# Layer outputs written d-innermost by ScalarE, two neighbour sums per tile, one s buffer, and the x rows written earlier

## The diff under test

ScalarE evicts layer 0 in two activations: the 64 hidden lines to a buffer `hidden` of their own (which the DMA to y_rows reads), and the 64 direct lines to `direct0`, one half on partitions 0 to 63 and the other on 64 to 127, with the columns in the order (b, d) in place of (d, b). Layer 1 goes to `direct1`, both halves of a tile in one row of 2,048 columns (b, 16 d). VectorE sums each once per tile (`sum0`, `sum1`), both within the even layer 1; the even half's sums of layer 0 are moved to the other partitions once at the end and added. s_tiles has one buffer in place of two, and reads the second copy of x. TensorE's transposes, ScalarE's copies and the DMA writes of x run one turn earlier: those of tile i + 2 come after the even layer 0 within tile i (before: those of tile i + 1 after the odd layer 0 of tile i). SyncE's addresses are worked out ahead of its waits.

```diff
...
         emb = [sb(f"emb{n}", [P, XD]) for n in range(EMBS)]
 
         x_stage = sb("x_stage", [P, PIECES, P])
-        x_tiles = sb("x_tiles", [P0, NX, COLS])
-        s_tiles = sb("s_tiles", [P, HALVES, RX, COLS])
+        head_tiles = sb("x_tiles", [P, NX, COLS])
+        x_tiles = head_tiles[0:P0]
+        s_tiles = sb("s_tiles", [P, RX, COLS])
         t_tiles = sb("t_tiles", [P, HALVES, RY, COLS])
         unit_ring = sb("unit_ring", [P, NUNIT, 2, COLS])
         high_ring = sb("high_ring", [P, NSPLIT, 2, COLS], F32R)
         low_ring = sb("low_ring", [P, NSPLIT, 2, COLS], F32R)
 
-        l0_out = sb("l0_out", [P, DH + 1, P])
-        l1_out = sb("l1_out", [P, DH + 1, P])
-        l0_cols = l0_out[:, 0:DH, :].rearrange("p d b -> p (d b)")
-        l1_cols = l1_out[:, 0:DH, :].rearrange("p d b -> p (d b)")
+        hidden = sb("hidden", [H1, COLS])
+        direct0 = sb("direct0", [P, COLS])
+        direct1 = sb("direct1", [P, HALVES, COLS])
         w0_sb = sb("w0_sb", [P0, len(PLAIN0), OUT])
@@ -197,6 +199,7 @@
 
         feat_a = sb("feat_a", [P, B])
         feat_b = sb("feat_b", [P, B])
+        direct0_sums = sb("direct0_sums", [P, B])
         wt3_sb = sb("wt3_sb", [P, M2])
         bt1_sb = sb("bt1_sb", [P, M1])
         w0_split_in = w0_split_in.rearrange("p (o n c) -> p o n c", o=2, c=OUT)
-        w1_split_in = l1_cols[:, 0:len(SPLIT1) * OUT]
+        w1_split_in = direct1[:, 0, 0:len(SPLIT1) * OUT]
         w1_split_in = w1_split_in.rearrange("p (n c) -> p n c", c=OUT)
 
 
 
-        wt1_sb = s_tiles[:, 0, 0, :].rearrange("p (a c) -> p a c", c=HID1)
-        wt2_sb = s_tiles[:, 0, 1, :].rearrange("p (a c) -> p a c", c=HID2)
+        wt1_sb = head_tiles[:, 0, :].rearrange("p (a c) -> p a c", c=HID1)
+        wt2_sb = head_tiles[:, 1, :].rearrange("p (a c) -> p a c", c=HID2)
         h1_sb = unit_ring[:, 0].rearrange("p n (q c) -> p (n q) c", c=BANK)
         h2_sb = unit_ring[:, 1].rearrange("p b (m c) -> p b m c", c=BANK)
...
             rows = x_dram[i]
-            return bass.AP(rows.tensor, rows.offset + k * (D * P) + h * COLS,
+            return bass.AP(rows.tensor, rows.offset + (F + k) * (D * P) + h * COLS,
                            [[0, UY], [RX * D * P, VX], [1, COLS]])
 
...
             def load_x(i, h, last_use=None):
                 written = i * (16 * X_WRITES) + 16 * X_WRITES
+                views = [x_view(i, h, j) for j in range(NX)]
                 if last_use is not None:
 
                     sp.wait_ge(units_formed, last_use)
                 sp.wait_ge(x_written, written)
                 for j in (2, 0, 1, 4, 3):
-                    sp.dma_start(x_tiles[:, j, :], x_view(i, h, j)).then_inc(x_loaded[j], 16)
-
-            def load_s(i, h, turn=None):
+                    sp.dma_start(x_tiles[:, j, :], views[j]).then_inc(x_loaded[j], 16)
+
+            def load_s(i, h, done=None, turn=None):
+                views = [s_view(i, h, k) for k in range(RX)]
                 for k in range(RX):
                     if turn is not None:
 
-                        sp.wait_ge(units_formed, turn.units + 2 * (k + 1))
-                    sp.dma_start(s_tiles[:, h, k, :], s_view(i, h, k)).then_inc(s_loaded[h][k], 16)
+                        sp.wait_ge(units_formed, before(done, turn).units + 2 * (k + 1))
+                    sp.dma_start(s_tiles[:, k, :], views[k]).then_inc(s_loaded[k], 16)
 
             def write_y(i, h):
-                sp.wait_ge(l0_evacuated, 2 * i + h + 1)
-                sp.dma_start(y_dram[i, h], l0_cols[0:H1, :]).then_inc(y_written[h], 16)
+                to = y_dram[i, h]
+                sp.wait_ge(hidden_ready, 2 * i + h + 1)
+                sp.dma_start(to, hidden[:]).then_inc(y_written[h], 16)
 
             def load_t(i, h):
+                views = [t_view(i, h, j) for j in range(RY)]
                 sp.wait_ge(y_written[h], 16 * (i + 1))
                 for j in range(RY):
-                    sp.dma_start(t_tiles[:, h, j, :], t_view(i, h, j)).then_inc(t_loaded[h][j], 16)
+                    sp.dma_start(t_tiles[:, h, j, :], views[j]).then_inc(t_loaded[h][j], 16)
 
 
             write_x(0)
@@ -356,22 +367,31 @@
             load_x(0, 1, C0.units)
             write_y(0, 0)
             load_t(0, 0)
-            load_s(0, 1)
+            write_x(1)
+            load_x(1, 0, before(0, L1_EVEN).units)
             write_y(0, 1)
             load_t(0, 1)
-            with sp.Fori(0, TILES - 1) as i:
-                write_x(i + 1)
-                load_x(i + 1, 0, before(i, L1_EVEN).units)
-
-                load_s(i + 1, 0, before(i, L1_EVEN))
+            load_s(0, 1, 0, L1_EVEN)
+
+            def tile(i, next_rows):
+
                 write_y(i + 1, 0)
                 load_t(i + 1, 0)
+                if next_rows:
+                    write_x(i + 2)
                 load_x(i + 1, 1, before(i, L1_ODD).units)
-                load_s(i + 1, 1, before(i, L1_ODD))
+                load_s(i + 1, 0, i, L1_ODD)
                 write_y(i + 1, 1)
                 load_t(i + 1, 1)
-
-            sp.wait_ge(units_formed, before(TILES - 1, L1_LAST).units)
+                if next_rows:
+                    load_x(i + 2, 0, before(i + 1, L1_EVEN).units)
+                load_s(i + 1, 1, i + 1, L1_EVEN)
+
...
-            def tile(i, next_rows, next_gathered, count):
-
+            def layer0_odd(i):
                 pe.wait_ge(l0_evacuated, i * HALVES + 1)
                 layer0(i, L0_ODD)
 
-                pe.wait_ge(x_staged, i + 1)
-                pe.wait_ge(next_gathered, count)
-                transpose_x(next_rows)
+            def layer1_even(i):
                 pe.wait_ge(l1_evacuated, i * HALVES + 1)
                 layer1(i, L1_EVEN)
+
+            def layer0_even(i):
                 pe.wait_ge(l0_evacuated, i * HALVES + 2)
                 layer0(i, L0_EVEN)
+
+            def layer1_odd(i, turn=L1_ODD):
                 pe.wait_ge(l1_evacuated, i * HALVES + 2)
-                layer1(i, L1_ODD)
-
-            tile(0, emb[1], gathered[1], 16 * F)
-            with pe.Fori(0, (TILES - EMBS) // EMBS) as turn:
+                layer1(i, turn)
+
+            def next_x(i, n, count):
+                pe.wait_ge(x_staged, i)
+                pe.wait_ge(gathered[n], count)
+                transpose_x(emb[n])
+
+            layer0_odd(0)
+            next_x(1, 1, 16 * F)
+            layer1_even(0)
+            layer0_even(0)
+            next_x(2, 0, 2 * (16 * F))
+            layer1_odd(0)
+            with pe.Fori(0, (TILES - EMBS) // EMBS - 1) as turn:
                 for n in range(EMBS):
-                    tile(turn * EMBS + (n + 1), emb[n], gathered[n], (turn + 2) * (16 * F))
+                    i = turn * EMBS + (n + 1)
+                    layer0_odd(i)
+                    layer1_even(i)
+                    layer0_even(i)
+                    next_x(i + 2, (n + 3) % EMBS, (turn + (n + 3) // EMBS + 1) * (16 * F))
+                    layer1_odd(i)
+            for i in range(TILES - 3, TILES - 1):
+                layer0_odd(i)
+                layer1_even(i)
+                layer0_even(i)
+                if i + 2 < TILES:
+                    next_x(i + 2, (i + 2) % EMBS, ((i + 2) // EMBS + 1) * (16 * F))
+                layer1_odd(i)
             i = TILES - 1
-            pe.wait_ge(l0_evacuated, i * HALVES + 1)
-            layer0(i, L0_ODD)
-            pe.wait_ge(l1_evacuated, i * HALVES + 1)
-            layer1(i, L1_EVEN)
-            pe.wait_ge(l1_evacuated, i * HALVES + 2)
-            layer1(i, L1_LAST)
+            layer0_odd(i)
+            layer1_even(i)
+            layer1_odd(i, L1_LAST)
 
             def three_passes(out, high, low, moving_high, moving_low, first, last):
@@ -577,15 +617,31 @@
             def highs1(i, turn, which):
                 highs(STEPS1, P, i, turn, which)
 
-            def evacuate0(i, turn):
-
+            def evacuate0(i, turn, tile, h):
+
+                if not (isinstance(tile, int) and tile == 0):
+                    if h == 0:
+                        act.wait_ge(y_written[1], tile * 16)
+                    else:
+                        act.wait_ge(y_written[0], (tile + 1) * 16)
+                elif h == 1:
+                    act.wait_ge(y_written[0], 16)
                 act.wait_ge(splits_used, before(i, turn).splits + C0.splits)
-                nc.scalar.activation(l0_cols, ps_0[:], ACT.Relu, bias=b0_sb[:]).then_inc(l0_evacuated, 1)
-
-            def evacuate1(i, turn):
+                nc.scalar.activation(hidden[:], ps_0[0:H1, :], ACT.Relu, bias=b0_sb[0:H1]).then_inc(hidden_ready, 1)
+                if h == 0 and not (isinstance(tile, int) and tile == 0):
+
+                    act.wait_ge(sums0, tile * LEVELS0)
+                nc.scalar.activation(direct0[h * H1:(h + 1) * H1, :].rearrange("p (b d) -> p d b", d=DH), ps_0[H1:P, :].rearrange("p (d b) -> p d b", d=DH),
+                                     ACT.Relu, bias=b0_sb[H1:P]).then_inc(l0_evacuated, 1)
+
```

(188 more changed lines are left out.)

2 lines of the change are left out of this document (removed).

## What the kernel has to compute

```python
B, F, D = 2048, 39, 16
e = stack([tbl_f[ids[:, f]] for f in range(39)], axis=1)       # (B, 39, 16), fp32

def cin_layer(h, h0, W, b):
    z = einsum('bhd,bmd->bhmd', h, h0).reshape(B, -1, D)
    return relu(einsum('oc,bcd->bod', W, z) + b[None, :, None])

y0 = cin_layer(e, e, W0, b0)                 # W0 (128, 39*39)
hidden, direct0 = y0[:, :64], y0[:, 64:]
direct1 = cin_layer(hidden, e, W1, b1)       # W1 (128, 64*39)
z = concatenate([direct0, direct1], axis=1).sum(axis=-1)       # sum over d
h = concatenate([z, dense_ctx], axis=1)
h = relu(h @ W_top1 + b_top1)
h = relu(h @ W_top2 + b_top2)
y = h @ W_top3
```

## The kernel as it stood

| what | before |
|---|---|
| time, median of 3 runs | 1587.52 us (1583.36 to 1589.44) |
| time of the profiled execution | 1585.52 us |
| span of the profiled execution | 1583.7 us |
| TensorE matmul busy | 1468.9 us, 93%, 4,320 instructions, 4,112 of them in the 16 tiles |
| VectorE busy | 1430.1 us, 90% |
| ScalarE busy | 394.1 us, 25% |
| GpSimd busy | 1158.2 us, 73% |
| the 64 sums over d on VectorE | 61.1 + 34.1 + 33.9 = 129.1 us |
| TensorE instructions before 200 us | 298 |
| the last layer's eviction | ends near 1528 us |
| DMA, mean | 163 GB/s |

### Profiler output for the unedited kernel

One profiled execution on the slowest core, in us unless ns is written; L12 is line 12 of the kernel. 1 busy time (PEld: TensorE's weight loads), 2 busy tenths in 40 slices (PEclk: granted clock), 3 DMA queues, 4 the chain that ended last, 5 costly groups with the idle time before them and its releaser, 6 DMA issues.

```text
span 1583.7 us, 13928 instructions
## 1 busy us (share of the span) xinstructions
PE 1468.9 (93%) x4320; PEld 804.6 (51%) x4320; DVE 1430.1 (90%) x707; ACT 394.1 (25%) x309; POOL 1158.2 (73%) x643
## 2 busy tenths in 40 slices
PE   0069999999999999999999999999999999999999
PEld 0035555555555555555555555555555455555565
DVE  1068999999999999999999999999999999999972
ACT  0012222222222222222212222222212222222244
POOL 7788888888888888888888888888888888100000
PEclk9989999999999999999999999999999999999999
DMA  2588758676787758776787868676777768666300
GB/s 66 112 213 211 174 152 194 164 182 160 200 190 180 190 148 193 171 171 162 198 191 183 186 158 194 162 179 165 186 190 180 190 144 191 161 165 169 80 0 1
DMA packets 112522, 257.54 MB, mean 163 GB/s; under 512 B 19691, under 2 KB 54224, under 8 KB 112485
## 3 DMA queue, kind: packets, MB, share of 16 engines
q1 hardware_dynamic: 92054, 251.84, 63.6%
q0 software_dynamic: 20448, 5.45, 3.7%
HBM read 236.50 MB, written 20.72 MB: 162 GB/s over the span
## 4 chain that ended last, share of the span: by engine, by line
DVE 27%; PE 26%; DMA 20%; issue 15%; SPq 8%; POOL 2%; ACT 1%; DVEq 0%; ACTq 0%; POOLq 0%
DVE unit_ring L701 23%; PE ps L418 17%; DMA x_tiles<-x_rows 11%; DMA x_rows<-x_stage 6%; PE ps L429 5%; SPq L334 3%; SPq L320 3%; DMA y_rows<-l_out 2%; POOL emb L387 2%; SPq L350 2%; DVE low_ring L741 2%; DVE l_out L780 2%; ACT l_out L583 1%; PE ps L492 1%; PE ps L493 0%
## 5 line engine op out<-in xcount | busy, mean ns | idle before, releaser
L387 POOL DMA_INDIRECT emb<-in_tbl,ids_ring x624 | 1148.9, 1841 | 190.2 <-issue 190.2
L418 PE MATMUL ps<-unit_ring,w_sb 128*128 128x512 f32 (+1 forms) x2304 | 1029.5, 598 | 46.5 <-DVE unit_ring L701 43.3
L701 DVE TENSOR_TENSOR unit_ring<-s_tiles,t_tiles 128x2048 f32<-128x2048 f32 x320 | 717.1, 2285 | 12.8 <-PE ps L418 7.8
L418 PEld LDWEIGHTS ps<-unit_ring,w_sb 128*128 128x128 f32 (+1 forms) x2304 | 432.5, 191 | 558.1 <-issue 490.6
L570 ACT ACTIVATE high_ring<-unit_ring 128x2048 fp32r<-128x2048 f32 (+1 forms) x160 | 279.0, 1744 | 869.3 <-DVE unit_ring L701 869.1
L741 DVE TENSOR_TENSOR low_ring<-unit_ring,high_ring 128x2048 fp32r<-128x2048 f32 (+1 forms) x160 | 331.4, 2071 | 2.5 <-ACT high_ring L570 2.5
L701 DVE TENSOR_TENSOR unit_ring<-x_tiles 117x2048 f32<-117x2048 f32 (+1 forms) x128 | 252.9, 2020 | 87.4 <-DMA x_tiles<-x_rows 87.1
L429 PE MATMUL ps<-high_ring,w_high 128*128 128x512 f32 (+1 forms) x576 | 243.2, 503 | 0.0
L429 PE MATMUL ps<-high_ring,w_low 128*128 128x512 f32 (+1 forms) x576 | 179.3, 393 | 0.0
L429 PE MATMUL ps<-low_ring,w_high 128*128 128x512 f32 (+1 forms) x576 | 177.9, 390 | 0.0
L429 PEld LDWEIGHTS ps<-high_ring,w_high 128*128 128x128 f32 (+1 forms) x576 | 109.1, 189 | 86.8 <-issue 76.4
(11 more groups left out here) (40 smaller groups left out, 184.8 us busy)
## 6 DMA issues: line engine op xcount, KB each, us to landing
s_tiles<-x_rows SPq DMA_DIRECT2D x160, 512.0 KB, 16.1
x_tiles<-x_rows SPq DMA_DIRECT2D x160, 468.0 KB
t_tiles<-y_rows SPq DMA_DIRECT2D x128, 512.0 KB, 7.7
emb<-in_tbl,ids_ring POOLq DMA_INDIRECT x624, 7.1
x_rows<-x_stage SPq DMA_DIRECT2D x32, 256.0 KB, 7.9
y_rows<-l_out SPq DMA_DIRECT2D x32, 256.0 KB, 3.0
x_rows<-x_stage SPq DMA_DIRECT2D x16, 128.0 KB, 7.1
x_rows<-x_stage SPq DMA_DIRECT2D x32, 56.0 KB, 7.6
```

What stands on the lines that cost most here:

```text
L387: nc.gpsimd.indirect_dma_start(out=emb[i % EMBS][:, f * D:(f + 1) * D], out_offset=None, in_=tables[f], in_offset=bass.IndirectOffsetOnAxi ...
L418: mm = nc.tensor.matmul(acc[:, cols], weights[:, order.index(pair), :], unit_ring[0:rows, slot, n, cols], start=(first and n == 0), stop=( ...
L701: nc.vector.tensor_tensor(out[:, 0:len(unit), :], operand(left, [a for a, _ in unit]), operand(right, [b for _, b in unit]), ALU.mult).the ...
```

## Expected

The prediction took VectorE and TensorE, neck and neck in the steady stage, to bound the kernel. Terms: -26 us lighter VectorE, +15 stall, +2 lower clock, -1 steadier early tiles, giving 1577 us, range 1556 to 1599.

## Measured

Slower: a run takes 0.69% more time than it did.

The changed kernel takes 1597.3 us (median of 18 runs, 1589.87 to 1601.87) against 1586.47 us of 18 runs of the kernel before measured beside it: ratio 1.0069, 95% interval 1.0058 to 1.0081. It is slower by 10.8 us, or 0.7%, where 1577 us had been forecast.

What follows compares the result with a forecast made beforehand.

Steps and rivals of the forecast that it cites:

- VectorE and TensorE neck and neck, TensorE's floor 87.3 us per tile: Steady stage: VectorE busy 494.42, TensorE 495.94 of 500 us; tiles take 89.5 us, about 33 us over the floor in all.
- The lighter VectorE gives back 26 us: Steady tiles: four strided sums become two, freeing VectorE 2.3 us or more per tile; 26 of 33 us come back.
- just keeps up: Later gathers, at 2.2 us each or 86.7 us a tile, were said to just keep up with TensorE's 87.3 us.
- A stall of 15 us at tile 2: About 162 us, TensorE's earlier transposes of x want 117 gathers, 108 being out by 160 us: one stall, about 15 us.
- A lower clock behind the stall costs 2 us: After the stall at tile 2, a lower clock was to cost perhaps 2 us.
- The x rows written earlier, "off the path": Per tile, the x rows are written half a tile earlier, off the path, so that TensorE sets the pace.
- Split and strided evictions are harmless, one s buffer is free: Split evictions lie behind another layer, strided writes lengthen them harmlessly, one s buffer is refilled a layer 0 ahead: no cost.
- The strongest way to the other side: Gathers at 2.2 us each hold every transpose, start stall 25 us, only 10 us come back: 1603 us; slower given 0.18.

## Afterwards

### Why the prediction was wrong

The forecast was 1577 us, 10 us faster: 26 us back from a lighter VectorE over the steady tiles, 15 us lost once in a wait for gathers, 2 us for a lower clock behind it. The kernel took 1597.3 us. The main cause of the outcome is that the change transposes the next x before its gathers are done, so that TensorE, which works in program order, stands still until they are: 24.0 us at tile 2 and 2.0 to 2.2 us in seven later tiles. The changed kernel with only the transposes, copies and writes of x put back to their old turn took 1561.6 us, ratio to before 0.986, and the kernel before with only that turn moved took 1599.9 us, ratio 1.009. With the earlier turn kept and only 20 instead of 39 gathers made per tile from tile 2 on, the changed kernel took 1554.4 us, so it is the gathers that the early turn waits for. The last gather of all ends at 1337.8 us in the changed kernel and at 1337.6 us with x at its old turn; but from the last transposes to the end there are 257.5 us of work in the one and 212.5 us in the other.

Of the 23 us between the forecast change (-10 us) and that of the profiled spans (+13.1 us), 19 us lie in the tiles behind the start, which were to give back 26 us and gave 6.9, and 4 us in the start, which was to cost 16 us net and cost 20.0. That 1597.3 us still lies within the range of 1556 to 1599 us is due to the width of the range; the direction was wrong.

**VectorE and TensorE neck and neck, TensorE's floor 87.3 us per tile: right.** With 20 instead of 39 gathers in tiles 2 to 15 the changed kernel ran 87.2 us per tile; unhindered tiles of the changed kernel stand 87.1 us apart. The size of the reserve was a little high: the kernel before ran 291 TensorE instructions before 200 us and not 298, so its tiles took 89.3 us and not 89.5, and were 30 us over the floor and not 33.

**The lighter VectorE gives back 26 us: right of the mechanism, wrong for this kernel.** This is the step that failed most. With x at its old turn the tile went from 89.1 to 87.3 us, 1.8 us in each of 13 tiles or 23 us. In the changed kernel it went to 88.7 us only, since TensorE waited for gathers for 2.0 to 2.2 us in seven later tiles; from the first odd layer 1 to the last feature sum just 6.9 us came back. The prediction had put 86.7 us of gathers beside 87.3 us of TensorE and called it "just keeps up". That term was mis-read: the 225 GpSimd instructions in 500 us of the kernel before hold the load of ids too, 40 a tile and not 39, which makes 88.9 us a tile; and the last gathers of the tiles ended 88.3 us apart on average there, though GpSimd waited for nothing but its 0.30 us gaps. With the lighter VectorE and x at its old turn they ended 87.2 us apart, just TensorE's own pace. So there was no reserve to make up a late start with. The step also judged the gathers by their pace alone, where what counts is how long before the transposes they end: with x at its old turn that was 6.5 us at tile 2 and 1.4 us at the least, and in the changed kernel TensorE had to stand still for them in eight of 14 tiles. In the tiles that wait, the transposes follow one another at 89.3 us; why at that and not at 87.1 stays open.

**A stall of 15 us at tile 2: right in cause, mis-sized; it was 24.0 us.** The forecast's own terms, 9 missing gathers at 1.3 to 2.2 us from 160 us on and 7 us of landing, against a demand at 162 us, add up to 17 to 25 us and not to 15. Beside that it has two errors in opposite directions. The 108 instructions of GpSimd before 160 us in the kernel before were taken for gathers, but seven of them were four memsets and three loads of ids, so 16 of the 117 gathers were still missing and not 9. And the landing was taken as 7 us, the page's median, where the transposes began 1.4 us after the last gather's issue had ended. The gathers of the stall took 0.94 us and 0.30 us of gap each once VectorE had stopped, which bounded it. The start was 4 us better than before apart from this, so 20.0 us were lost by the first odd layer 1.

**A lower clock behind the stall costs 2 us: about right.** The granted clock was 0.50 of full speed between 175 and 185 us, the 1.2 GHz level, after TensorE had been idle from 163 us; the five transposes took 1.30 us instead of the 0.71 us of the kernel before, and the 16 records behind them 8.03 instead of 7.03 us, 1.6 us together. By the Trainium skill, "TensorE: Matmul & The Clock Gate", section "What's actually happening", the chip gates this clock by how busy TensorE has been; the trace agrees with its 0.50 after idleness.

**The x rows written earlier, "off the path": a small gain, eaten by the waits.** In the kernel before with only the turn of x moved, seven of 13 tiles took 88.0 to 88.2 us, and VectorE's waits for x_tiles behind its first fell from 28.6 to 12.9 us; with the three waits for gathers the mean was 89.0 us per tile where it had been 89.1. With the lighter VectorE nothing of it is seen: 87.1 us in unhindered tiles with the early turn, 87.0 with the old one.

**Split and strided evictions are harmless, one s buffer is free: right.** ScalarE's busy time rose from 394.1 to 491.0 us, and the kernel that has them with x at the old turn is 24 us faster than before.

**The strongest way to the other side** was named as gathers that hold every transpose and a stall of 25 us: 1603 us. That is what happened, with a stall of 24.0 us and half of the later transposes held. A slower kernel was given 18%, where the trace spoke for more: in the kernel before, a tile's last gather ends 15 to 19 us before its transposes (194.7 against 211.95 us for tile 2), and the change asks for x one layer 1 and one layer 0 sooner, which were 44 us there (168.03 to 211.95 us). A margin of 17 us against a demand 44 us earlier leaves a stall of about 27 us, before any model of paces.

**Why gathers take 2.2 us each.** In the kernel before, a gather that begins inside a two-input operation of VectorE (a product or a difference of two buffers) took 2.08 us on average, one that begins in a sum or while VectorE is idle 0.94 us, plus 0.30 us of gap. Of the 493 gathers that took over 1 us, 491 ended 0.81 to 0.85 us after the end of a two-input operation: one is held until the operation is over, and the next then begins within the following operation. So one gather passes per operation, and these begin 2.2 us apart. With the 160 differences of VectorE replaced by one-input operations of the same length, all 112 gathers begun inside those took 0.94 to 0.97 us, the later waits vanished, and the changed kernel took 1579.5 us. This agrees with the Trainium skill, "SBUF — State Buffer", section "Who interferes with whom": VectorE's second input comes through a read interface that it shares with GpSimd, while its reductions never contend on trn2. The same section also tells of a probe in which such two-input operations did not stall DMAs of GpSimd; for these indirect DMAs the measurement decides, and they are held. So GpSimd's pace is tied to the number of VectorE's two-input operations, 38 per tile against 39 gathers. In the old kernel 56 gathers began during the sums, in the new one 13. That the shorter sums themselves made the gathers late was not tried apart; the kernel with its old sums and the early turn had three waits of 2 us in later tiles, the changed one seven.

### What to carry to other kernels

Before asking for data earlier, measure how long it has been ready at the old place: if the margin (17 us here) is less than the shift (44 us), an in-order engine stops for the difference. In a program where two engines run neck and neck, look for the third one whose pace comes within a few per cent; a lighter second engine is worth nothing past it. GpSimd's share of busy time (73%) hid this, because the gap between gathers does not count as busy: in the kernel before 624 gathers and their gaps fill 1339 of the first 1351 us.

### What the runs showed of the hardware

- An indirect DMA of 128 rows keeps GpSimd 0.94 us when VectorE is idle or in a one-input sum, and up to 3.06 us when it begins inside two-input operations; it then ends 0.81 to 0.85 us after the end of one of them (491 of 493 in the kernel before).
- VectorE's sum over groups of neighbours: 1,024 elements in 1.21 us contiguous and 1.91 us with a step of 512 bytes; 2,048 contiguous in 2.28 us.
- The d-innermost write, a step of 32 or 64 bytes per element, costs ScalarE 2.14 us (64x1024) and 2.05 us (128x1024) instead of 1.11 us. So ScalarE pays 98 us where VectorE saves 73 us; with x at its old turn it pays, where ScalarE is busy 32% of the time.
